# Attention context by 32 x 32 block transposes on VectorE, the latent in two column tiles, and one rounding step moved to ScalarE, in a latent-attention and feed-forward layer

## What was changed

It has four parts.

- Context: the four TensorE transposes per quad ("ct") and the eight per half ("cn"), with ScalarE's copies of both, are gone. VectorE transposes the accumulator in blocks of 32 x 32 out of PSUM ("turn"), takes the reciprocal of the sums, scales, and puts the features of two quads side by side in one block; a second block transpose ("back", one for two quads) gives the operand of "wo". W_O's rows are loaded in the matching order, by eight small transfers.
- Latent: "ckv" computed the 64 features twice, side by side, for 512 tokens, with weights of 128 columns. It now computes them once, with two column tiles of 64, each over 256 tokens, and is half as many columns to copy.
- k: each of its two steps now has two matmuls of 256 columns in the two row tiles, which write both k banks; the second step waits for the two matmuls of the first (`k_passed`).
- The rounding of the second part of q and k moves from VectorE ("mid") to ScalarE ("cast").

The planner's windows, slacks and costs are set anew, which changes the order of the steps on every engine; one example of the windows stands first in the diff.

```diff
@@ planner, one of several tables @@
-    "context": [(0.018, 0.421), (0.631, 1.204)],
-    "ffn": [(0.466, 0.960), (1.069, 1.450)],
+    "context": [(0.008, 0.411), (0.631, 1.166)],
+    "ffn": [(0.466, 1.000), (1.069, 1.438)],
...
--- before.py
+++ after.py
+PARTS = ("hi", "cast", "low")
...
-        context = [("ct", b, a, quad) for quad in range(QUADS)]
-        for p in range(TC // 2 + 1):
-            context += [("cn", b, a, p)] if p < TC // 2 else []
-            context += [("wo", b, a, p - 1)] if p else []
-        put("context", b, a, context)
+        put("context", b, a, [("wo", b, a, p) for p in range(TC // 2)])
...
-        wdkv = sb("wdkv", [P, DT, P])
+        wdkv = sb("wdkv", [P, DT, CKV])
...
-        ckvT = sb("ckvT", [P, N])
+        ckvT = sb("ckvT", [P, NCH, D])
...
-        late = sb("late", [P, 9 * CH])
+        late = sb("late", [P, 8 * CH])
...
-        rden = sb("rden", [P, TC, QUAD])
+        rden = sb("rden", [P, 2, CH // 32])
...
-        ctx_raw = late[:, 4 * CH:6 * CH].rearrange("p (i n) -> p i n", i=2)
+        turned = late[:, 4 * CH:6 * CH].rearrange("p (i n) -> p i n", i=2)
+        attn = late[:, 4 * CH:6 * CH].rearrange("p (t d) -> p t d", t=TC)
+        ctx_nT = late[:, 6 * CH:8 * CH].rearrange("p (c n) -> p c n", c=DT)
         y = late[:, 6 * CH:8 * CH].rearrange("p (t d) -> p t d", t=TC)
-        ctx_nT = late[:, 8 * CH:9 * CH]
...
-                    sp.dma_start(wo[:], w_o_t.rearrange("(t p) c -> p t c", p=P)).then_inc(scales_loaded, 16)
+                if kind == "o load":
+                    of_head = w_o_t.rearrange("(pair two h w) c -> two h w pair c", two=2, h=QUAD, w=DH)
+                    for h in range(QUAD):
+                        for i in range(2):
+                            at = 32 * h + DH * i
+                            sp.dma_start(wo[at:at + DH], of_head[i, h]).then_inc(wo_loaded, 16)
...
-                    pool.wait_ge(part1_ready, turn[("mid",) + rest_] + 1)
-                    nc.gpsimd.tensor_tensor(parts[:, which, 2, dt], rest[:, n % 2], parts[:, which, 1, dt], ALU.subtract)\
+                    pool.wait_ge(part1_ready, turn[("cast",) + rest_] + 1)
+                    nc.gpsimd.tensor_tensor(parts[:, which, 2, dt], rest[:, turn[("mid",) + rest_] % 2], parts[:, which, 1, dt], ALU.subtract)\
...
+                if kind == "cast":
+                    b, a, which, dt = rest_
+                    wait_taken(act, WHICH[which], b, a, dt)
+                    nc.scalar.activation(parts[:, which, 1, dt], rest[:, turn[("mid",) + rest_] % 2], ACT.Copy).then_inc(part1_ready, 1)
                 if kind == "ckv copy":
                     b, a = rest_
                     if b:
                         wait_filled(act, "v", b - 1, a, TC // 2 - 1)
-                    nc.scalar.activation(ckvT[:, CH * a:CH * (a + 1)], src[:], ACT.Copy).then_inc(psum_taken[bank], 1)
+                    nc.scalar.activation(ckvT[:, a], src[:, 0:D], ACT.Copy).then_inc(psum_taken[bank], 1)
...
-                if kind == "ctx copy":
-                    b, a, quad = rest_
-                    bank, before = accumulator(b, a, quad)
-                    i = half(b, a) * QUADS + quad
-                    act.wait_ge(products, products_of(b, a, quad, KEY_TILES[a][-1]))
-                    if i > 1:
-                        wait_filled(act, "ct", (i - 2) // QUADS // NCH, (i - 2) // QUADS % NCH, (i - 2) % QUADS)
-                    nc.scalar.activation(ctx_raw[:, i % 2], psum[bank][:], ACT.Copy).then_inc(psum_taken[bank], 1)
-                if kind == "cn copy":
-                    b, a, p = rest_
-                    if p:
-                        wait_filled(act, "wo", b, a, p - 1)
-                    elif (b, a) != (0, 0):
-                        wait_filled(act, "wo", *half_before(b, a), TC // 2 - 1)
-                    nc.scalar.activation(ctx_nT, src[:], ACT.Copy).then_inc(psum_taken[bank], 1)
...
                     nc.vector.tensor_tensor(rest[:, n % 2], src[:], parts[:, which, 0, dt], ALU.subtract)\
                       .then_inc(psum_taken[bank], 1)
+                if kind == "turn":
+                    b, a, quad = rest_
+                    bank, before = accumulator(b, a, quad)
+                    dve.wait_ge(products, products_of(b, a, quad, KEY_TILES[a][-1]))
+                    if quad == 0 and (b, a) != (0, 0):
+                        dve.wait_ge(dve_done, residual_ready)
+                    if quad == 2:
+                        dve.wait_ge(ctx_ready, DT * half(b, a) + 1)
+                    nc.vector.transpose(turned[:, quad % 2], psum[bank][:]).then_inc(psum_taken[bank], 1)
                     dve.wait_ge(psum_taken[bank], before + 1)
-                    nc.vector.tensor_copy(parts[:, which, 1, dt], rest[:, n % 2]).then_inc(part1_ready, 1)
-                if kind == "ctx norm":
-                    b, a, quad = rest_
-                    heads = src[:].rearrange("p (t h w) -> p t h w", t=TC, h=QUAD)
-                    if quad == 0 and (b, a) != (0, 0):
+                    blocks = turned[:, quad % 2].rearrange("p (t w) -> p t w", w=32)
+                    done = step_done(nc.vector.reciprocal(rden[:, quad % 2], blocks[:, :, DH]))
+                    dve.wait_ge(dve_done, done)
+                    both = turned[:, 0].rearrange("p (t i w) -> p t i w", i=2, w=DH)[:, :, quad % 2]
+                    ctx_scaled = step_done(nc.vector.tensor_tensor(both, blocks[:, :, 0:DH],
+                                                                   rden[:, quad % 2].unsqueeze(2).broadcast_to((P, CH // 32, DH)),
+                                                                   ALU.mult))
+                if kind == "back":
+                    b, a, c = rest_
+                    if c == 0 and (b, a) != (0, 0):
                         wait_filled(dve, "x2t", *half_before(b, a), DT - 1)
-                    dve.wait_ge(psum_filled[bank], before + 1)
-                    done = step_done(nc.vector.reciprocal(rden[:], heads[:, :, :, DH]))
-                    dve.wait_ge(dve_done, done)
-                    features = y[:, :, QUAD * DH * quad:QUAD * DH * (quad + 1)].rearrange("p t (h w) -> p t h w", w=DH)
-                    nc.vector.tensor_tensor(features, heads[:, :, :, 0:DH],
-                                            rden[:].unsqueeze(3).broadcast_to((P, TC, QUAD, DH)), ALU.mult)\
-                      .then_inc(psum_taken[bank], 1)
+                    dve.wait_ge(dve_done, ctx_scaled)
+                    nc.vector.transpose(ctx_nT[:, c], turned[:, 0]).then_inc(ctx_ready, 1)
                 if kind == "wo add":
                     b, a, p = rest_
                     if n == 0:
-                        dve.wait_ge(scales_loaded, 16 * 3)
+                        dve.wait_ge(scales_loaded, 16 * 2)
                     dve.wait_ge(psum_filled[bank], before + 1)
-                    nc.vector.tensor_tensor(y[:, 2 * p:2 * p + 2, :], src[:].rearrange("p (t d) -> p t d", t=2),
+                    nc.vector.tensor_tensor(attn[:, 2 * p:2 * p + 2, :], src[:].rearrange("p (t d) -> p t d", t=2),
                                             bo[:].unsqueeze(1).broadcast_to((P, 2, D)), ALU.add).then_inc(psum_taken[bank], 1)
                     dve.wait_ge(psum_taken[bank], before + 1)
                     for t in (2 * p, 2 * p + 1):
-                        last = moments("lna", TC * a + t, y[:, t, :])
+                        last = moments("lna", TC * a + t, attn[:, t, :])
...
-                        w = wq[:, c, P * rest_[2]:P * (rest_[2] + 1)] if kind == "q" else wdkv[:, c, :]
-                        last = nc.tensor.matmul(dst[:], w, xT[:, c, :], start=(c == 0), stop=(c == DT - 1))
+                        if kind == "q":
+                            last = nc.tensor.matmul(dst[:], wq[:, c, P * rest_[2]:P * (rest_[2] + 1)], xT[:, c, :],
+                                                    start=(c == 0), stop=(c == DT - 1))
+                        for i in range(2 if kind == "ckv" else 0):
+                            last = nc.tensor.matmul(dst[CKV * i:CKV * (i + 1), 0:D], wdkv[:, c, :], xT[:, c, D * i:D * (i + 1)],
+                                                    start=(c == 0), stop=(c == DT - 1), skip_group_check=True)
                     last.then_inc(psum_filled[bank], 1)
                 if kind == "k":
                     b, a, dt = rest_
                     if dt == 0:
                         wait_taken(pe, "ckv", b, a)
-                    rows = slice(CKV * dt, CKV * (dt + 1))
-                    nc.tensor.matmul(dst[:], wuk[rows, P * dt:P * (dt + 1)], ckvT[rows, CH * a:CH * (a + 1)],
-                                     start=True, stop=True)\
-                      .then_inc(psum_filled[bank], 1)
+                        banks = [place("k", b, a, i) for i in range(DT)]
+                        wait_past(pe, psum_taken[banks[1][0]], banks[1][1])
+                    else:
```

(76 more changed lines are left out.)

74 lines of the change are left out of this document (37 added, 37 removed), and 2 rows, old and new, of the table ENGINE.

## The computation

```python
def attn(x, W_DQ, W_UQ, W_DKV, W_UK, W_UV, W_O, b_O):
    q = (x @ W_DQ.T) @ W_UQ.T
    c_kv = x @ W_DKV.T                       # latent, 64 features
    k, v = c_kv @ W_UK.T, c_kv @ W_UV.T      # 16 heads of 16
    p = softmax(causal(q @ k.T / 4.0))
    return concat_heads(p @ v) @ W_O.T + b_O

def ffn(x):
    x = fwht(x * SU_ug) / 64
    x = silu(x @ W_gate.T * (Wscale_ug[1024:] * 64)) * (x @ W_up.T * (Wscale_ug[:1024] * 64))
    x = fwht(x * SU_dp) / 64
    return x @ W_down.T * (Wscale_dp * 64)

x = x + layernorm(attn(layernorm(x)))
x = x + layernorm(ffn(layernorm(x)))
```

## The kernel as it stood

| | us |
|---|---|
| median of 3 runs (952.38 to 952.52) | 952.44 |
| the profiled execution, its own time | 951.24 |
| span of its records | 949.4 |
| TensorE matmul (PE) busy | 920.1 (97%) |
| VectorE (DVE) busy | 662.2 (70%) |
| ScalarE (ACT) busy | 494.0 (52%) |
| GpSimd (POOL) busy | 214.6 (23%) |

### Its profile

How to read it: one execution, slowest core, us unless ns; L and a number is a source line. 1 busy time by engine, 2 the same in 40 slices (tenths; PEclk the granted TensorE clock), 3 DMA queues, 4 the chain that set the end, 5 groups by cost and what they waited for, 6 DMA issues and landing times.

```text
span 949.4 us, 14382 instructions
## 1 busy us (share of the span) xinstructions
PE 920.1 (97%) x4912; PEld 466.3 (49%) x4912; DVE 662.2 (70%) x1848; ACT 494.0 (52%) x1067; POOL 214.6 (23%) x347
## 2 busy tenths in 40 slices
PE   6999999999999999999999999999999999999996
PEld 3444444435554654446454473445554465334745
DVE  5589896677886777678887686577897675762441
ACT  2355563655555266655664436564664636667321
POOL 3533320120321122222131123021131113111302
PEclk9999999999999999999999999999999999999998
DMA  8990701142210003571120205160220001000000
GB/s 249 296 286 31 226 2 34 35 134 53 62 35 2 1 23 99 175 226 53 46 73 1 68 12 167 48 186 3 62 85 1 1 2 46 1 2 1 12 11 23
DMA packets 72863, 68.17 MB, mean 72 GB/s; under 512 B 9171, under 2 KB 72275, under 8 KB 72787
## 3 DMA queue, kind: packets, MB, share of 16 engines
q1 hardware_dynamic: 72246, 66.72, 23.5%
q10 hardware_dynamic: 544, 0.52, 0.2%
HBM read 37.47 MB, written 29.36 MB: 70 GB/s over the span
## 4 chain that ended last, share of the span: by engine, by line
PE 86%; DVE 6%; ACT 2%; issue 2%; DMA 2%; SPq 1%; POOL 0%; POOLq 0%; DVEq 0%; ACTq 0%
PE psum_X L1361 24%; PE psum_V L1315 13%; PE psum_X L1296 12%; PE psum_X L1268 12%; PE psum_X L1375 12%; DVE row_max L1046 3%; PE psum_X L1341 3%; PE psum_X L1232 3%; PE psum_X L1200 1%; PE psum_X L1325 1%; DMA wug<-w_up_t 1%; ACT probs L955 1%; PE psum_X L1249 1%; PE psum_X L1333 1%; PE psum_X L1210 1%
## 5 line engine op out<-in xcount | busy, mean ns | idle before, releaser
L955 ACT ACTIVATE probs<-psum_X 128x512 f32<-128x512 f32 (+3 forms) x768 | 332.2, 497 | 195.5 <-PE psum_X L1296 188.8
L1361 PE MATMUL psum_X<-late,wug 128*128 128x512 f32 x512 | 255.1, 599 | 1.6 <-ACT late L984 1.4
L1052 DVE CUSTOM_DVE_ANT_0 psum_X<-psum_X,mask 128x128 f32<-128x128 f32 (+3 forms) x384 | 184.0, 504 | 66.4 <-PE psum_X L1268 64.1
L1268 PE MATMUL psum_X<-k_stack,q_stack 96*128 96x512 bf16 (+3 forms) x768 | 216.9, 327 | 3.3 <-DVE row_max L1046 0.9
L1296 PE MATMUL psum_X<-q_stack,k_stack 99*128 99x512 bf16 (+3 forms) x768 | 213.4, 327 | 2.7 <-DVE row_max L1046 0.3
L875 POOL TENSOR_SCALAR_AFFINE_SELECT probs<-probs 128x512 f32<-128x512 f32 x128 | 81.9, 640 | 415.7 <-ACT probs L955 415.6
L1049 DVE TENSOR_REDUCE row_max<-psum_X 128x1 f32<-128x512 f32 x192 | 131.3, 684 | 29.5 <-PE psum_X L1268 29.1
L1315 PE MATMUL psum_V<-probs,v_ones 128*32 128x512 f32 (+3 forms) x1536 | 143.7, 491 | 0.6 <-ACT probs L955 0.2
L1296 PEld LDWEIGHTS psum_X<-q_stack,k_stack 99*128 99x128 bf16 x768 | 71.4, 97 | 116.0 <-issue 49.3
L1375 PE MATMUL psum_X<-wd,hT 128*128 128x256 f32 x512 | 126.1, 380 | 0.9 <-DVE hT L1166 0.9
L1268 PEld LDWEIGHTS psum_X<-k_stack,q_stack 96*128 96x128 bf16 x768 | 71.0, 98 | 111.6 <-issue 65.8
(11 more groups left out here) (96 smaller groups left out, 699.3 us busy)
## 6 DMA issues: line engine op xcount, KB each, us to landing
k_stack<-k_scratch SPq DMA_DIRECT2D x30, 384.0 KB, 4.6
q_stack<-q_scratch SPq DMA_DIRECT2D x24, 384.0 KB, 4.8
q_scratch<-parts SPq DMA_DIRECT2D x16, 384.0 KB, 3.3
k_scratch<-parts SPq DMA_DIRECT2D x16, 384.0 KB, 3.0
xr<-x SPq DMA_DIRECT2D x8, 512.0 KB, 3.8
q_scratch<-parts SPq DMA_DIRECT2D x16, 256.0 KB, 3.5
k_scratch<-parts SPq DMA_DIRECT2D x16, 256.0 KB, 3.1
out<-xr SPq DMA_DIRECT2D x16, 256.0 KB, 2.1
```

The costliest lines, as they stand in the source:

```text
L955: nc.scalar.activation(probs[:, slot, h, columns], src[:, columns], ACT.Exp, scale=DH ** -0.5)\
L1052: nc.vector.tensor_tensor_reduce(src[:, 0:keys], src[:, 0:keys], mask[:, CH - keys:CH], 1.0, MASKED, ALU.add, ALU.max, row_max[:, i % 2, c ...
L1268: last = nc.tensor.matmul(dst[:, keys * i:keys * (i + 1)], q_stack[0:KS, a, head + i, P * qt - CH * a:P * (qt + 1) - CH * a], k_stack[0:KS ...
L1361: last = nc.tensor.matmul(psum[bank][:], wug[:, c, j0:j0 + P], x2T[:, c, :], start=(c == 0), stop=(c == DT - 1))
```

## Measured

Change in run time: -0.19%.

The changed kernel takes 950.9 us (median of 11 runs, 949.27 to 952.75), the kernel before 952.33 us beside it; the ratio is 0.9981, 95% interval 0.9972 to 0.9990. It is faster by 0.2%, where 928 us had been forecast: about 25 us of TensorE work are gone and 1.4 us are gained. The kernel before takes 951.7 to 952.8 us in some executions and 953.5 to 954.5 us in others, so its median beside a run lies between 952.3 and 953.7 us, and a gain taken from two medians is uncertain by 1 to 2 us; the intervals of the ratios take this in.

The account below looks back on a forecast made before the run. TensorE was taken to bound the kernel where the change acts: 21 us of transposes and 7 us of latent saved, less 3 us for k waits and tile-shape changes, net 25 us, giving 928 us, range 922 to 937.

Parts of the forecast that it names:

- nearly one for one: TensorE, busy 248.96 of 250 us between 200 and 450 us: work leaving its list shortens the time by almost its length.
- few us of new waits: On TensorE, above all where row maxima are dense: no more than a few us, since VectorE and ScalarE have room.
- The amount of work removed: TensorE's list: 21 us of context transposes and 7 us of latent go, 3 us come back; net 25 us leave.
- the changes of tile shape: TensorE: some 16 changes, with 8 waits of a k pair for the pair before, at most 0.16 us each, 3 us together.
- The 7 us: Latent projection on TensorE: two column tiles side by side cost about half of 1.82 us, saving 8 x 0.86 us.
- VectorE's share: VectorE gains 31 us of block transposes, loses 18 us of casts: from 662 to about 675 us, still under TensorE.
- both engines have room: VectorE at 73% of the shorter span and ScalarE, busy for 52%, can take the moved work.
- no gain at the ends: Start and end of the kernel, where TensorE is loose (15.1 us of matmuls in the last 24.4): nothing gained there.

## Afterwards

### Why the prediction was wrong

The prediction said that TensorE bounds the kernel, so that 25 us of TensorE work less come off the time nearly one for one, with at most a few us of new waits: 928 us. The changed kernel takes 950.9 us against 952.33 us. The step that failed is "nearly one for one", and with it the "few us of new waits": TensorE's idle time grew by 17.3 us, and 6.9 us went to a lower clock.

**Main cause: TensorE's work was not worth its length.** A busy share of 97%, and 248.96 of 250 us in the middle, had been read as TensorE being the only limit. With 21.5 us of TensorE work cut out of the kernel before, in its own lists, with nothing added and no step moved, the time fell from 952.30 to 941.99 us, 10.3 us, about half of the cut. The first 14.8 us of that cut gained about 10 us by themselves, the next 6.7 us nothing that stands out of the scatter. The steps that are left wait for row maxima, masks and copies that take as long as ever, and a removed step in part only uncovers such a wait: idle time on TensorE rose by 6.0 us in that kernel, 4.0 us of it for these three. Another 3.4 us went to half clock, and 3.7 us to the steps that are left, which take longer from start to start; why they do isn't shown.

**Second cause: the lists were laid out anew.** In the changed kernel 25.4 us of TensorE work are gone (transposes 21.5, latent 6.1, less 2.2 for k), idle time rose by 17.3 us, from 29.3 to 46.6, and 13.9 us of work ran at half clock, which costs 6.9 us. The same new work in the order of the kernel before took 946.1 us, 6 to 7.5 us less than the kernel before beside it, where the change's own order gained 1.4 us; the old work in the changed kernel's order took 990.5 us, 36.8 us more. The clearest place is the start. The kernel before has weight products between the row-maximum scores near 45 us; in the changed kernel they stand behind them, and TensorE waits 5.7 us for row maxima and a copy between 40 and 49 us, against 0.6 us before. The waits of TensorE in the changed kernel (waiting step, waited for, us in total, times, longest; L1323 are the products with v, L1276 the scores for the row maxima, L1294 the transpose of the row maxima, L1370 the last multiplication of the feed-forward block and hT its input):

```profile
PE psum_V L1323 <- POOL probs L876: 4.1, 3, 2.3
PE psum_X L1294 <- DVE row_max L1036: 3.6, 2, 2.7
...
PE psum_X L1370 <- DVE hT L1165: 2.3, 2, 1.4
PE psum_X L1276 <- DVE row_max L1036: 2.2, 4, 1.7
```

In the kernel before, no wait for row maxima is longer than 0.5 us, none for masks shows, and the one for hT is a single one:

```profile
PE psum_X L1375 <- DVE hT L1166: 0.9, 1, 0.9
PE psum_X L1268 <- DVE row_max L1046: 0.9, 3, 0.5
```

Mending single places helped little. With the start in the old order and GpSimd's masks freed from a stall the kernel took 946.8 us, 5.6 us less than the kernel before; waits of the same kind came up elsewhere.

**Half clock behind the waits.** The prediction had no term for it. Where TensorE was busy for 3.81 of 7 us, and for 7.03 of 10 us, the granted clock fell to its lower level (1.2 of 2.4 GHz) for the next 6.8 us each time; in the kernel before, busy for 6.20 and 9.82 us in the same stretches, it stayed at the full level. With 6.51 us of work at half clock behind it, the wait of 2.3 us at 712 us thus cost up to 3.3 us more. The page "TensorE: Matmul & The Clock Gate" of the Trainium skill, section "What's actually happening", has it that the throttled level is the default and "activity releases the throttle"; by that rule waits that cluster cost more than their length, and the trace agrees in the two stretches above. The length of such a stretch is not fixed by the waits ahead of it: behind the same waits near 45 us it was 6.8 us in the changed kernel and 10.2 us in the one whose residual addition on VectorE waits longer, an edit that acts only later. No run here held the clock up with the waits in place, so what they cost at full clock isn't measured.

**The amount of work removed was right.** 25 us were forecast and 25.4 us measured: 21.5 us of transposes where 21 had been forecast, 6.1 us of latent instead of 7, and against them 2.2 us for k. Another 1.5 us come back as the wait inside k, so that k costs 3.7 us where 3 us had been set for it and the changes of tile shape together; those changes were not measured by themselves. The 7 us came from 0.86 us a latent, although half of 1.82 us is 0.91; 0.76 us were saved on average. Two column tiles of 64 run side by side: the latent takes 1.01 us instead of 1.82 us where the timelines show it. The page "TensorEngine Tiling (Array Packing)" of the Trainium skill, section "Theoretical Speedup", gives up to twofold for a dimension of 64 or less; the 0.81 us saved of 1.82 agree.

**VectorE's share was right, in part by luck.** VectorE was forecast at 675 us busy and shows 674.7 us. A block transpose of 512 columns takes 0.71 us out of PSUM and out of SBUF, where 0.68 and 0.56 us had been set, so the transposes take 34.1 us instead of 31; as much less in the rest made the sum come out. That both engines have room held too: with the block transposes cut to a sixteenth the changed kernel took 949.8 us where with the full transposes it took 950.9 us, so 1 to 3 us hang on them, given the scatter; in the old order, cutting them and ScalarE's rounding made the kernel no faster (949.4 us against 946.1 us, with twice as much work at half clock: 26.5 us against 13.1). Even so the sums did not help: room on average says nothing on when one step is done.

**The ends.** The forecast of no gain at the ends held for the end. At the start the changed kernel loses: its first product with v stands at 80.7 us against 71.0, and the 384th of 1536 records of these products at 249.6 against 244.9 us.

**What stays open.** How the 24 us that were not gained split between removal and order. About 11 us are lost by removal alone (21.5 us cut, 10.3 to 11.0 gained) and 4 to 6 us by the change's own order compared with the old one. The other 7 to 9 us are left over: they may lie in laying out the new work at all, whose lists can't be the old ones word for word, of which 1.5 us are the wait inside k and 1 to 2 us the added work on VectorE and ScalarE, but no run takes them apart.

### What to carry to other kernels

A TensorE that is busy for 97% is not yet the only limit: in a kernel whose steps alternate between engines, its work fills time in which its own later steps wait, and what is cut is worth its length only until those waits show. Before pricing a cut, test its worth by cutting the work alone, with nothing added and no step moved; here that would have said 10 us, not 25. Where a planner lays out the lists, hold the order fixed while judging the work, since the order alone moved the old work by 37 us and the new work by 4 to 6.

### What the runs showed of the hardware

- GpSimd and VectorE hold each other up. GpSimd's addition of 128x4 took 1.83 us instead of 0.2 beside four VectorE operations with two SBUF inputs; once it ran first, the four took 2.77 us instead of 1.66 beside GpSimd's masks; and two small VectorE steps took 2.34 us instead of 0.49 beside two subtractions on GpSimd. The page "SBUF — State Buffer" of the Trainium skill, section "SBUF: two separate sides", calls the pair of ports that both engines share "an exclusive lock, not a bandwidth split"; the trace agrees in that GpSimd's addition ended only with the last of the four operations, and a step of a few columns can so hold up all that stands behind it.
- A kernel whose TensorE has clustered waits scattered more from run to run: the changed kernel's work in the order of the kernel before, with block transposes and ScalarE's rounding cut short, ran from 944.98 to 952.07 us, with mean granted clocks from 0.990 to 0.982, the faster the higher the clock; the kernel before beside it ran from 951.66 to 954.48 us at 0.996 to 0.998.
